# All of U in a batch's first tile, rows normalised a tile sooner, and a batch's closing steps moved behind the next batch's first maxima

### What is the reference?

```python
x, context: (4, 1024, 256), (4, 77, 192); 16 heads of 64
h = layernorm(x)
q = h @ Wq; k = context @ Wk; v = context @ Wv          # per batch and head
dots = einsum('bhnd,bhmd->bhnm', q, k) * 64 ** -0.5
out = softmax(dots) @ v                                  # heads joined: (4, 1024, 1024)
x = x + tanh(g_xattn) * (out @ Wo + bo)
# then x + tanh(g_ffn) * ffn(layernorm(x)), which reads mean, variance and two routing products of each row of x
```

### What was edited?

The five groups of U are all multiplied in step 0 of a batch (three in step 0 and two in step 1 before); ScalarE makes the high part of the first group behind the second third of tile 0's exponentials and the other four at the end of the step; VectorE makes the first low part behind the low part of the next tile's h, and the others behind the reciprocal. The rows of tile t+2 are normalised in step t, where tile t+1 was normalised at the head of step t. The closing steps of batch b (two routing products, a copy of the statistics, two copies of routing sums) stand in step 0 of batch b+1, behind its maxima and the first low part of U. VectorE's loop over the middle batches is written out.

```diff
         def u_fills(t):
-            return range(0, 3) if t == 0 else range(3, UN) if t == 1 else range(0)
+            return range(UN) if t == 0 else range(0)
...
                             if j == 1 and t < (TB - 1 if last else TB):
                                 high_h(b * TB + t + 1, t + 1)
-                            if j == 1 and t == 1:
-                                for n in u_fills(t):
-                                    high_u(b, n)
                             act.wait_ge(max_made, 3 * (b * TB + t) + j + 1)
...
                             ins.then_inc(exp_made, 1)
+                            if j == 1 and t == 0:
+                                high_u(b, 0)
                     if t == 0:
-                        for n in u_fills(t):
+                        for n in range(1, UN):
                             high_u(b, n)
...
-            def low_u(b, t):
-                for n in u_fills(t):
-                    bank, hi, lo = u_group(n)
-                    dve.wait_ge(u_hi, UN * b + n + 1)
-                    dve.tensor_tensor(lo, bank, hi.bitcast(F32), ALU.subtract).then_inc(u_lo, 1)
+            def low_u(b, n):
+                bank, hi, lo = u_group(n)
+                dve.wait_ge(u_hi, UN * b + n + 1)
+                dve.tensor_tensor(lo, bank, hi.bitcast(F32), ALU.subtract).then_inc(u_lo, 1)
...
                 for t in range(TB + 2):
-
-                    if 1 <= t < (TB - 1 if last else TB):
-                        dve.wait_ge(h_turned, b * TB + t)
-                        normalise(b * TB + t + 1, t + 1)
-                    if t == TB + 1 and not last:
-                        dve.wait_ge(h_turned, b * TB + TB)
-                        normalise(b * TB + TB + 1, TB + 1)
                     for j, (c0, c1) in enumerate(SCOLS):
...
+                    if t == 0:
+                        low_u(b, 0)
+                        if not first:
+                            close_row(b - 1)
+                    if t < (TB - 2 if last else TB):
+                        dve.wait_ge(h_turned, b * TB + t + 1)
+                        normalise(b * TB + t + 2, t)
...
-                    if t == 1:
-                        low_u(b, t)
                     if t < TB:
                         dve.wait_ge(exp_made, 3 * (b * TB + t + 1))
                         dve.reciprocal(rc[:, t % 2], sm[:, t % 2]).then_inc(recip_made, 1)
                     if t == 0:
-                        low_u(b, t)
+                        for n in range(1, UN):
+                            low_u(b, n)
+
+            def close_row(b):
+
                 dve.wait_ge(mv_made, TB * (b + 1))
                 for j in range(2):
                     route_product(TB - 1, j)
-                rows = slice(b * TB, (b + 1) * TB) if last else bass.ds(b * TB, TB)
+                rows = slice(b * TB, (b + 1) * TB)
                 dve.tensor_scalar(MV[:, rows], mvb[:], 0.0, None, ALU.add).then_inc(mv_kept, 1)
...
             batch_row(0, True, False)
-            with dve.Fori(1, B - 1) as b:
+            for b in range(1, B - 1):
                 batch_row(b, False, False)
             batch_row(B - 1, False, True)
+            close_row(B - 1)
```

### What does the profiler show before the change?

How to read it: one execution, slowest core, us unless ns; L and a number is a source line. 1 busy time by engine, 2 the same in 40 slices (tenths; PEclk the granted TensorE clock), 3 DMA queues, 4 the chain that set the end, 5 groups by cost and what they waited for, 6 DMA issues and landing times.

```text
span 865.7 us, 20108 instructions
## 1 busy us (share of the span) xinstructions
PE 818.6 (95%) x7374; PEld 710.9 (82%) x7374; DVE 529.9 (61%) x1506; ACT 519.2 (60%) x2088; POOL 255.7 (30%) x217
## 2 busy tenths in 40 slices
PE   8999988999899899899999999999889999998995
PEld 6789977998899799878888888878778778886774
DVE  2567876666677577853655346554786745645553
ACT  2678657875787698456765566645655357623332
POOL 1142413331342254202441124301433026654000
PEclk9999999999999999999999999999999999999999
DMA  9710000100011001110011001100001003220000
GB/s 261 242 43 30 34 26 13 36 29 22 12 37 36 14 25 37 41 35 2 20 39 43 1 2 33 44 25 2 10 30 50 13 2 135 69 68 25 8 7 12
DMA packets 31686, 34.92 MB, mean 40 GB/s; under 512 B 4144, under 2 KB 29808, under 8 KB 31600
## 3 DMA queue, kind: packets, MB, share of 16 engines
q1 hardware_dynamic: 29920, 30.80, 10.9%
q0 software_dynamic: 960, 2.62, 1.0%
q10 hardware_dynamic: 720, 0.39, 0.2%
HBM read 16.50 MB, written 13.11 MB: 34 GB/s over the span
## 4 chain that ended last, share of the span: by engine, by line
PE 72%; DVE 11%; ACT 6%; issue 5%; POOL 3%; DMA 2%; DVEq 0%; SPq 0%; POOLq 0%
PE psum L1293 14%; PE psum L685 13%; PE psum L649 9%; PE psum L1407 5%; PE psum L630 3%; PE psum L1428 3%; PE psum L1438 3%; PE psum L1327 3%; ACT cross_probs L402 2%; PE psum L581 2%; PE psum L665 2%; PE psum L1384 2%; PE psum L1683 2%; PE psum L597 2%; POOL window_E L851 1%
## 5 line engine op out<-in xcount | busy, mean ns | idle before, releaser
L402 ACT ACTIVATE cross_probs<-psum,cross_mx 128x77 f32<-128x77 f32 x512 | 159.3, 364 | 55.8 <-DVE cross_mx L490 55.7
L851 POOL TENSOR_TENSOR window_E<-window_E,window_wrc 128x768 f32<-128x768 f32 x64 | 93.3, 1472 | 233.8 <-DVE window_wrc L1206 226.7
L322 POOL TENSOR_TENSOR cross_probs<-cross_probs,cross_rc 128x1232 f32<-128x1232 f32 x32 | 72.4, 2261 | 218.1 <-DVE cross_rc L558 218.1
L402 ACT ACTIVATION_READ_ACCUMULATOR cross_probs<-psum,cross_mx 128x1 f32 x512 | 125.1, 246 | 0.0
L899 ACT ACTIVATE window_E<-psum,window_wmx 128x192 f32<-128x192 f32 x256 | 103.7, 435 | 28.9 <-DVE window_wmx L1155 28.6
L685 PE MATMUL psum<-cross_Uhi,cross_pThi 128*128 128x256 f32 x320 | 93.1, 291 | 5.4 <-DVE cross_pTlo L498 5.4
L685 PE MATMUL psum<-cross_Uhi,cross_pTlo 128*128 128x256 f32 x320 | 90.5, 283 | 0.0
L685 PE MATMUL psum<-cross_Ulo,cross_pThi 128*128 128x256 f32 x320 | 90.4, 283 | 0.0
L685 PEld LDWEIGHTS psum<-cross_Uhi,cross_pThi 128*128 128x128 f32 x320 | 61.1, 191 | 7.2 <-issue 4.8
L1155 DVE TENSOR_REDUCE window_wmx<-psum 128x4 f32<-128x768 f32 x64 | 58.2, 950 | 8.7 <-PE psum L1334 8.5
L1407 PE MATMUL psum<-window_WoT,window_OT 128*128 128x256 f32 x256 | 62.0, 385 | 1.0 <-ACT window_OT L940 1.0
(11 more groups left out here) (249 smaller groups left out, 1956.7 us busy)
## 6 DMA issues: line engine op xcount, KB each, us to landing
all_XR<-x SPq DMA_DIRECT2D x4, 1024.0 KB, 13.0
x_rows<-cross_x1b SPq DMA_DIRECT2D x32, 128.0 KB, 1.7
all_XR<-cross_x1b SPq DMA_DIRECT2D x32, 128.0 KB, 2.0
z_rows<-all_XR SPq DMA_DIRECT2D x32, 128.0 KB, 1.7
out<-window_outb SPq DMA_DIRECT2D x32, 128.0 KB, 1.7
window_Wst<-WqkvT SPq DMA_DIRECT2D x1, 1536.0 KB, 6.2
cross_WqT<-xWqT SPq DMA_DIRECT2D x1, 1024.0 KB, 14.1
cross_Wo<-xWo SPq DMA_DIRECT2D x1, 1024.0 KB, 15.0
```

What stands on the lines that cost most here:

```text
L322: pool.tensor_tensor(pr, pr, cols(rc[:, t % 2], M), ALU.mult).then_inc(probs_made, 1)
L402: ins = act.activation(probs[:, t % 4, at], banks_s[j][:, M * hd - c0:M * (hd + 1) - c0], ACT.Exp, bias=mx[:, t % 2, hd:hd + 1], accum_out ...
L851: pool.tensor_tensor(e, e, cols(rc[:, t % 2, 4 * g:4 * g + 4], 3 * W), ALU.mult).then_inc(probs_made, 1)
```

### How fast was the old version?

| | |
|---|---|
| time, median of 3 runs | 870.42 us (866.15 to 872.3) |
| profiled execution, its own time | 867.44 us |
| its span | 865.7 us |
| PE busy | 818.6 us (95%) |
| DVE busy | 529.9 us (61%) |
| ACT busy | 519.2 us (60%) |
| POOL busy | 255.7 us (30%) |
| granted TensorE clock, most slices | 9 tenths or more |
| PE busy from 60 to 112 us (late tiles of batch 0) | 52.00 of 52.00 us |
| PE busy from 112 to 140 us (start of batch 1) | 23.00 of 28.00 us |
| PE busy from 195 to 225 us (start of batch 2) | 26.06 of 30.00 us |
| PE busy from 275 to 310 us (start of batch 3) | 32.59 of 35.00 us |

### What was predicted before the run?

TensorE was taken to bound the cross attention; some 14 us winnable, less new waiting, left 1.3, 2.8, 3.3 and 0.9 us by batch, 8.3 in all: 870.4 - 8.3 = 862.1. Predicted: 862.5 us, between 857 and 867.5.

### Did it help?

The kernel now needs 1.3% less time.

After the change the kernel takes 857.18 us (median of 4 runs, 854.26 to 858.31), against 870.31 us before: a ratio of 0.9869, 95% interval 0.9838 to 0.99. The profiled execution has a span of 852.5 us against 865.7.

The account below looks back on a forecast made before the run.

Parts of the forecast that it names:

- The main cause: First steps of each batch, cross attention: TensorE loses time there, the change acts only there; some 14 us can be won.
- a normalising of 2.47 us: Normalising right behind the reciprocal: no longer ahead of the turn, helping rows a tile sooner remove most of 4.9 us.
- U in one step hides the waits on its last low part: First turn of probabilities: a tile of scores now stands between it and U, so the 5.7 us of waits go.
- the moved closing steps start the first maxima about 1.4 us earlier: Closing steps end just ahead of the first maxima; with them moved, the maxima start about 1.4 us earlier.
- the term given back: U's fifth group waits for the second low part: 3, 1, 1 us in batches 1 to 3; about 1 more per batch.
- Some 14 us to be won: TensorE's waits on U's last low part, normalised rows, low probabilities and low h, less about 2.5 us out of reach.
- The gains by batch: What is left after the new waiting: about 1.3, 2.8, 3.3 and 0.9 us, 8.3 in all.
- The 1.9 us on the low part of h: TensorE's waits on the low part of h, counted among the 14 us; about 1 of it outside the rows shown.
- The rival: Step 0: closing steps and normalising delay U's low parts and the reciprocal 4 to 5 us a batch; 874; no own chance.

### Why the prediction held, and where its sum was off

The forecast was 862.5 us, between 857 and 867.5; the kernel took 857.18 us, inside the range by 0.18 us. Of the 13.1 us between the medians about 10 are the change's: at an equal mean clock of 0.999 the spans are 862.1 to 862.8 us before and 852.5 after. The rest goes with the granted TensorE clock, which differs from run to run in both kernels; in the two profiled executions it lies in the first 40 us. So the change gave more than the 8.3 us forecast, and the draw of the clock added 3 us on top; that the time still fell into the range is as much luck as merit. The likeliest class, within 1% (0.53), did not come; faster by over 1% (0.42) did.

**The main cause** is the one forecast: TensorE no longer waits for VectorE in the first steps of a batch. In the cross attention its waits for VectorE went from 17.9 to 6.2 us, and the stretch from batch 1's first scores to the last turn of probabilities from 241.69 to 232.05 us. The largest single piece is a few row normalisings on VectorE that took 2.1 to 2.5 us instead of 0.32: writing out VectorE's loop over the middle batches, with nothing else changed, makes them short and takes 6.51 us off that stretch. Normalising the rows sooner, with nothing else changed, removes the same piece in another way: 2.22 us measured, about 6.9 without three falls of the clock in that trace.

**That such a piece was there** the prediction read from one row, a normalising of 2.47 us right behind VectorE's reciprocal, and it said that moving it would cure it. Right: with the rows normalised sooner alone, and the loop kept, none takes over 0.57 us. What it missed is that the loop sets it off. The reciprocal releases a GpSimd product of 2.25 us. In the loop the normalising starts 0.27 us behind the reciprocal's start and lasts until 0.14 us after the product's end; written out it starts after 0.17 us and takes 0.32. The Trainium skill, "SBUF — State Buffer", section "Who interferes with whom", says that VectorE in a 2-port mode and GpSimd share one pair of ports, which whoever issues first holds for its whole instruction. The trace agrees in part: the normalising that starts 0.16 us ahead of the product takes 0.32 us, but the one of 2.46 us starts ahead of it too, by 0.07 us of the record, so the recorded starts do not show who came first. That the ports are what it waits for was not tried by itself; that it waits out the product is borne out by all four long ones, which end 0.14 to 0.15 us behind the product's end. What in the loop makes it late stays open: steps 4 to 7 of the same loop start 0.16 to 0.17 us behind the reciprocal and stay short, although they have computed addresses too.

**That U in one step hides the waits on its last low part**, 5.7 us, was right: none is left at the turn of the probabilities. Net of the new waits it is worth nothing that can be seen: with U put back alone the stretch grows by 1.41 us, and a fall of the granted clock to 0.50 behind one wait of 2.62 us accounts for about 1.57.

**That the moved closing steps start the first maxima about 1.4 us earlier** was nearly right: 1.2 us are theirs. In all the maxima start 1.7 us earlier in batch 1 (5.41 to 3.69 after the first scores) and 2.0 in batch 2, of which the loop written out alone gives 0.2 and 0.8. Put back alone in the changed kernel, the closing steps cost 3.78 us, the most of the four parts; 1.69 of that is a fall of the clock in batch 1, and the rest 0.7 us in each of three batches, since the making of U's fourth group waits longer for the first low part (2.82 us in batch 1 where it waits 1.61).

**The step that was off is the term given back.** The prediction put about 3 us of new waiting on U's low parts into batch 1, 1 into each of batches 2 and 3, and another microsecond or so a batch on the low parts of h and of the probabilities. Measured are 1.61 and 0.24 us in batch 1, 0.25 in each of batches 2 and 3 on U, and a single 0.28 on the probabilities: 2.6 us in place of some 9 (3 + 1 + 1 + 4 x 1). It expected the wait at U's fifth group, for the second low part; VectorE had that out early enough to leave 0.24 us, and the 1.61 us stand at the fourth group, for the first low part, where the sum had nothing. So batches 1 to 3 gained 4.14, 4.39 and 1.11 us where 2.8, 3.3 and 0.9 were forecast, and batch 0 about 0.9 of the 1.3.

The sum itself does not close as it is written. Some 14 us to be won less some 9 given back is 5, not 8.3; with the maxima 1.4 us earlier in three batches it would be about 9, but no sentence counts them in. The gains by batch that make the 8.3 are given without their terms, and 870.4 - 8.3 is 862.1, where 862.5 was forecast. The 1.9 us on the low part of h hold about 1 us that no part of the change touches, the wait at the first scores of all (1.01 us before, 1.02 after).

**The rival**, that closing steps and normalising in step 0 delay U's low parts by 4 to 5 us a batch, did not come true: the longest such wait is 1.61 us, and batches 2 and 3 have 0.25 us each.

The parts overlap. Put back one at a time they cost 3.78 (closing steps), 1.57 (normalising), 1.41 (U) and 1.14 us (loop), 7.9 in all of 9.64; without the falls of the clock it is about 2.1, 1.6, nothing and 1.1. The loop is worth 6.51 us in the old order and 1.14 in the new, as the new order keeps the normalising away from the product by itself.

### What carries over to other kernels?

Where the engine that sets the pace has gaps only at the joints of a loop, look at what stands last on the other engines there: bookkeeping ahead of the first maxima delayed them by 1.2 us a batch here and cost about 2 us in all. An instruction that is seven times longer in some places than its median (2.47 against 0.33 us) is waiting: look at what another engine starts just then, and at where the long one ends. And taking away one wait moves the load to the next one in line: with the rows sooner alone, the wait on U's last low part grew from 5.7 to 8.8 us, and the granted clock fell behind it, so that 2.22 us were left of about 6.9. Before a part is given a price from one trace, compare the clock inside the stretch that is measured.

### What was not expected of the hardware?

The same normalising, in the same place behind the reciprocal, took 2.47 us inside VectorE's loop and 0.32 with the loop written out; it happened twice in each of two batches and cost 2.6 us of TensorE's time per batch. The loop has address steps of 0.05 to 0.11 us on VectorE's queue, but it has them at its short normalisings as well, so that they are the reason is not shown.

The granted clock fell to 0.50 inside the stretch in three traces, five times, each time behind a wait of TensorE of 2.16 to 2.82 us; behind waits of up to 1.94 us there it did not fall.

The kernel before, unchanged, had spans from 862.2 us at a mean granted clock of 0.999 to 872.0 at 0.984 on one chip, all of one core. In the profiled pair it is the clock ahead of batch 1: 0.83 and 0.77 in two stretches before, 1.00 in the same stretches after; two matmuls of 462 columns of the first tile's scores take 0.97 us before and 0.58 after. Ahead of the first of these falls TensorE waits for the load of its first weights. In the two traces whose clock stays at 1.00 from 10 to 20 us it waited 1.67 and 1.73 us, in the six others 1.81 to 2.75. The change does not touch that load; that its length decides was not tried.
